# A gated cross-attention block with experts: the third layer's query stack loaded from ScalarE's queue

## The chip, the cores and the metric

The kernel runs on one NeuronCore of a Trainium2 chip. The metric is the device time of one execution in microseconds. Engines are named as in the profile: PE is TensorE (PEld its weight loads), DVE is VectorE, ACT is ScalarE, POOL is GpSimd, SP is SyncE. SPq and ACTq are the instruction queues of SP and ACT, which issue DMAs, compute register values and check semaphores.

## What is computed

The reference is a block of four parts over x (32 batches of 256 tokens by 256 features), each added to x with a gate:

```python
x = x + tanh(g_xattn[0]) * cross_attention_0(layernorm(x), ctx, mask)
x = x + tanh(g_ffn[0])   * recurrent_cell(layernorm(x))
x = x + tanh(g_xattn[1]) * cross_attention_1(layernorm(x), ctx, group_prob, mask)
x = x + tanh(g_ffn[1])   * (self_attention(layernorm(x)) + top2_of_8_experts(layernorm(x)))
```

Attention has 16 heads of 16 features. The last line is the one that matters here: softmax of q k / 4 over 256 keys, and beside it eight experts (256 by 256), of which the two with the largest gate count:

```python
attn = softmax(einsum('bqhd,bkhd->bhqk', q, k) / sqrt(16))
attn_out = einsum('bhqk,bkhd->bqhd', attn, v)
moe_out = einsum('bsef,bse->bsf', einsum('bsd,edf->bsef', x, W_experts) + b_experts, combine)
return attn_out + moe_out
```

## The kernel before

The kernel goes through three layers (L = 0, 1, 2): the first cross attention with the recurrent cell of the second part in it, the second cross attention, and the self attention with experts. Each layer is a software pipeline over the 32 batches. A step t handles attention of batch m = t, preparation of batch n = t + 1 (normalising, projecting queries and keys), output of batch l = t - 1 and the loading of batch p = t + 2. Each engine has its own program, written out by hand for one step and repeated by `steps` (line 326), mostly in a loop over two steps. Semaphores (`Signal`, line 36) order the engines against each other; an engine's own instructions run in the order in which they stand.

The matmuls are in fp32 split into a high and a low part. So that one matmul over 96 rows makes three products of two heads, queries and keys of a batch are stored to memory (`q_d`, `k_d`) in both parts and loaded again in another arrangement: `q_stack` and `k_stack`, each [128 partitions, 2 slots, ...], a slot for a batch. Each stack of a batch takes six DMAs of 128 KB, each to 16 partitions, in rows of 1 KB.

On SP, a step of the third layer (`body`, line 429) stores the two query parts, then the two key parts, then runs `load_stacks` (line 412): it waits until all four stores of batch n have landed (`parts_stored`) and until the scores that used this slot before are made, and issues six query loads and six key loads. Behind these stands the store of the output y.

A third-layer step on PE has two phases. In the first, 16 units `tops` (line 1218) make scores of queries by keys, from which DVE takes row maxima; between them stand projections and experts. The first unit waits for all 12 loads (`stack_loaded`). In the second, `probabilities` (line 1308), 16 units u = 0 to 15 make the scores again the other way round (`stacked`, line 1259) in two PSUM banks that alternate, with half experts between them (`between`, line 1501) and, at odd u, the product of the probabilities with the values. ACT takes the exponential of each unit out of its bank (`exponential`, line 647), so PE waits ahead of unit u for the exponential of unit u - 2:

```python
if u >= 2:
    pe.wait_ge(probs_ready.sem, probs_ready.at(L, m, u - 1))      # line 1334
```

From u = 4 on an exponential has two waits: its scores, and the release of its buffer in `probs` (line 651).

On ACT, `experts_body` (line 722) begins with projections and experts, then moves the row shifts into `q_stack` with the one DMA that ACT issues in a step (`move_shifts`, line 668), and then runs the 16 exponentials; behind that of u = 2 stand the exponentials of the expert gate, behind those of u = 3 and 11 an expert's scaling, behind that of u = 14 a copy.

Of the kernel before, what the change touches and what calls it, by code (L numbers as in the profile page):

```python
# [7 lines left out]
F32 = mybir.dt.float32  # L8
# [14 lines left out]
HD = D // H  # L23
# [53 lines left out]
def flamingo_block(nc, io, out, B):  # L77
    ctx = ExitStack()
    with ctx:
        def sb(name, shape, dt=F32):  # L80
            return ctx.enter_context(nc.sbuf_tensor(name, shape, dt))
# [4 lines left out]
        def signal(name, *per):  # L86
            return Signal(sem(name), per, B)
# [6 lines left out]
        q_d = [nc.dram_tensor(f"q_d{L}", [B, 2, D, S], F32, kind="Internal").ap() for L in range(3)]  # L94
        k_d = [nc.dram_tensor(f"k_d{L}", [B, 2, D, S2 if L < 2 else S], F32, kind="Internal").ap() for L in range(3)]
# [62 lines left out]
        q_stack = sb("q_stack", [P, 2, PAIRS, S], F32R)  # L158
# [4 lines left out]
        k_stack = sb("k_stack", [P, 2, PAIRS, 2, S], F32R)  # L163
# [76 lines left out]
        parts_stored = signal("parts_stored", 64, 64, 64)  # L240
        stack_loaded = signal("stack_loaded", 192, 192, 192)
# [31 lines left out]
        scores_made = signal("scores_made", *NU)  # L273
# [40 lines left out]
        KN = [S2, S2, S]  # L314

        def tokens(ap):
            return ap.rearrange("(t p) d -> p t d", p=P)
# [8 lines left out]
        def steps(eng, L, body):  # L326

            def step(t, slot):
                def within(b):
                    return b if not isinstance(b, int) or 0 <= b < B else None  # L330
                body(slot, within(t), within(t + 1), within(t - 1), within(t - 2) if L == 0 else None, within(t + 2),
                     t + L * STEPS + 2)

            for t in range(-2, FIRST[L]):
                step(t, t % 2)
            with eng.Fori(FIRST[L], B - 3, 2) as t:
                step(t, 0)
                step(t + 1, 1)
            for t in range(B - 2, B + 2):
                step(t, t % 2)  # L340

        def layer_end(eng, L):

            eng.drain().then_inc(layer_done, 1)
            eng.wait_ge(layer_done, 5 * (L + 1))
# [41 lines left out]
        def load_rounds(eng, L, only=None):  # L387
            for i, (of, (loads, _)) in enumerate(numbered):
# [4 lines left out]
                for at, pitch, lo, src, *lane in loads:  # L393
# [3 lines left out]
                    dst = dst.rearrange("p (k o) -> p k o", k=chunks)  # L397
                    eng.dma_start(dst[:, :, lo:lo + width], src).then_inc(stage_in[i % 2], 16)

        block = ctx.enter_context(nc.Block())  # L400

        @block.sync
        def _(sp):
            for dst, src in first:
                sp.dma_start(dst, src).then_inc(first_in, 16)

            def store_parts(L, n, part, hl, ready, dst, N):
                sp.wait_ge(ready.sem, ready.at(L, n))
                sp.dma_start(dst[n, part].rearrange("(m p) t -> p m t", p=P),
                             hl[:, part, :, 0:N].bitcast(F32)).then_inc(parts_stored.sem, 16)  # L410

            def load_stacks(L, slot, n):

                sp.wait_ge(parts_stored.sem, parts_stored.at(L, n))
                sp.wait_ge(scores_made.sem, scores_made.at(L, n - 2))
                for stack, src, order in ((q_stack, q_d[L], (0, 0, 1)), (k_stack, k_d[L], (0, 1, 0))):
                    for par in range(2):
                        for i, part in enumerate(order):
                            rows = slice((3 * par + i) * HD, (3 * par + i + 1) * HD)
                            dst = stack[rows, slot] if stack is q_stack else stack[rows, slot, :, par, 0:KN[L]]  # L420
                            sp.dma_start(dst.bitcast(F32),  # L421
                                         src[n, part].rearrange("(j a d) t -> a d j t", a=2, d=HD)[par])\
                              .then_inc(stack_loaded.sem, 16)

            def store_y(L, l):
                sp.wait_ge(y_ready.sem, y_ready.at(L, l))
                sp.dma_start(tokens([x1_d, x3_d, out][L][l]), y[:]).then_inc(y_stored.sem, 16)

            def body(L, slot, m, n, l, r, p):
                if n is not None:  # L430
                    for part, ready in ((0, qh_ready), (1, ql_ready)):
                        store_parts(L, n, part, qhl, ready, q_d[L], S)
                if n is not None:
                    for part, ready in ((0, kh_ready), (1, kl_ready)):
                        store_parts(L, n, part, khl, ready, k_d[L], KN[L])
                    load_stacks(L, 1 - slot, n)
                if L == 1 and p is not None:
                    sp.wait_ge(x2_ready.sem, x2_ready.at(1, p))
                    sp.dma_start(tokens(x2_d[p]), x2[:]).then_inc(x2_stored.sem, 16)
                if l is not None:  # L440
                    store_y(L, l)
                if r is not None:
                    sp.wait_ge(hx_ready.sem, hx_ready.at(0, r))
                    sp.dma_start(tokens(hx_d[r]), hx[:]).then_inc(hx_stored.sem, 16)

            for L in range(3):
                steps(sp, L, lambda slot, m, n, l, r, p, number: body(L, slot, m, n, l, r, p))

                sp.wait_ge(y_stored.sem, y_stored.at(L, B - 1))
                if L == 0:  # L450
                    sp.wait_ge(hx_stored.sem, hx_stored.at(0, B - 1))
                if L == 1:
                    sp.wait_ge(x2_stored.sem, x2_stored.at(1, B - 1))
                if L < 2:
                    layer_end(sp, L)
# [157 lines left out]
        def _(act):  # L613
# [9 lines left out]
            def high(L, n, made, ready, part, bk, b, N):  # L623

                act.wait_ge(made.sem, made.at(L, n))
                act.wait_ge(parts_stored.sem, parts_stored.at(L, n - 1))
                for k in range(KT):
                    act.activation(part[:, 0, k, 0:N], work[:, bk, k * S:k * S + N], ACT.Identity,  # L628
                                   bias=col[f"{b}{L}"][:, k:k + 1]).then_inc(ready.sem, 1)
# [92 lines left out]
            def experts_body(L, slot, m, n, l, r, p):  # L722
                if n is not None:
                    act.wait_ge(xt_made.sem, xt_made.at(2, n))
                    act.wait_ge(exp_made.sem, exp_made.at(2, n - 2))
                    act.activation(turned_parts[:, 1 - slot, 0], work[:, 0, :], ACT.Copy).then_inc(xt_ready.sem, 1)
                if m is not None:
                    expert(slot, m, 0, 0)
                    expert(slot, m, 0, 1)
                if n is not None:  # L730
                    high(2, n, q_made, qh_ready, qhl, 1, "bq", S)
                if m is not None:
                    expert(slot, m, 1, 0)
                if n is not None:
                    high(2, n, k_made, kh_ready, khl, 0, "bk", S)
                if m is not None:
                    expert(slot, m, 1, 1)
                    shifts_turned(2, m)
                    move_shifts(slot, m)
                for u in range(16):  # L740
                    if m is not None:
                        exponential(2, m, u)
                        if u in (3, 11):
                            expert(slot, m, 2 + u // 11, 1)
                    if n is not None and u == 2:
                        act.wait_ge(logits_ready.sem, logits_ready.at(2, n))
                        for t in range(QT):
                            act.activation(ge[:, t, :], lg[:, t, :], ACT.Exp, bias=nmx[:, t:t + 1],
                                           accum_out=gsum[:, t:t + 1]).then_inc(gexp_ready.sem, 1)
                    if n is not None and u == 14:  # L750
                        act.wait_ge(comb_t_made.sem, comb_t_made.at(2, n))
                        act.activation(comb_t[:], work[0:3 * 32, 1, 0:S], ACT.Copy).then_inc(comb_t_ready.sem, 1)
                if m is not None:
                    attended_turned(2, m)
                if n is not None:

                    act.wait_ge(ebias_made.sem, ebias_made.at(2, n))
                    act.wait_ge(exp_read.sem, exp_read.at(2, n - 1))
                    act.wait_ge(exp_summed.sem, exp_summed.at(2, n - 1))
                    act.activation(ebias, work[:, 1, :], ACT.Copy).then_inc(ebias_ready.sem, 1)  # L760
# [820 lines left out]
```

## Time and profile before

| | |
|---|---|
| median of 3 runs | 3095.12 us (3090.06 to 3097.81) |
| the profiled execution | 3094.41 us, its span 3092.5 us |
| busy: PE, PEld | 2754.9 us (89%), 2121.7 us (69%) |
| busy: DVE, ACT, POOL | 65%, 41%, 34% |
| third layer | about 1943 us to the end |
| granted TensorE clock, mean | 0.978 |

Busy is the time in which an engine had an instruction under way. The mean granted clock is taken over the span; half speed is 1.2 GHz, full speed 2.4 GHz. The stretches at half speed lie at the beginnings of the layers. Times in rows count from the start of the span.

### The profile page before, as it was taken

What the parts mean: (1) busy time and instruction counts of PE and PEld (TensorE: products, weight loads), DVE (VectorE), ACT (ScalarE), POOL (GpSimd) and SP (SyncE); (2) the same over time, 40 slices, a digit from 0 to 9 for tenths busy, and PEclk for the clock granted to TensorE, in tenths of its full rate; (3) what the DMA queues carried; (4) which work ended last, traced back from release to release, by engine and by line L of the source; (5) the groups of instructions that cost most, each with busy time, mean ns of one, the idle gap of its engine ahead of it and who ended that gap; (6) DMA issues with size and microseconds to landing.
All of it is one profiled execution on the core that took longest, in us unless ns stands there. A gap on an engine that the chain in (4) does not pass through costs nothing.

```text
span 3092.5 us, 63605 instructions
## 1 busy us (share of the span) xinstructions
PE 2754.9 (89%) x19784; PEld 2121.7 (69%) x19784; DVE 2018.3 (65%) x4484; ACT 1267.6 (41%) x2724; POOL 1038.5 (34%) x1176
## 2 busy tenths in 40 slices
PE   2899899899899866999999999499999999999998
PEld 2677787787777754776776776366766676666765
DVE  4666656656656635777777776466666666666665
ACT  1333333333333322343343343155555555555554
POOL 2233433433433334444444442122222222222221
PEclk8999999999999988999999999699999999999999
DMA  5554454554454406777778775455455545655562
GB/s 139 109 107 93 105 109 92 105 105 96 103 105 97 82 28 130 166 160 158 164 161 162 162 159 112 97 103 109 89 103 103 105 92 103 106 100 96 103 104 58
DMA packets 350829, 346.31 MB, mean 112 GB/s; under 512 B 119112, under 2 KB 328176, under 8 KB 350640
## 3 DMA queue, kind: packets, MB, share of 16 engines
q1 hardware_dynamic: 316528, 250.53, 44.7%
q0 software_dynamic: 30288, 92.08, 10.6%
q10 hardware_dynamic: 3952, 2.93, 0.4%
q8 instruction: 34, 0.56, 0.1%
q14 instruction: 27, 0.22, 0.0%
HBM read 219.56 MB, written 124.78 MB: 111 GB/s over the span
## 4 chain that ended last, share of the span: by engine, by line
PE 72%; DVE 13%; issue 8%; DMA 3%; ACT 2%; POOL 2%; SPq 1%; DVEq 0%; ACTq 0%; POOLq 0%
PE score L1122 25%; PE dense L1122 20%; PE work L1122 13%; PE o_ps L1122 10%; DVE top L856 6%; DVE qhl L831 2%; PE work L1134 2%; DMA k_stack<-k_d 1%; PE dense L1360 1%; SPq L421 1%; DVE score L883 1%; PE work L1252 1%; DVE xn L823 1%; ACT probs L652 1%; ACT att_n L718 1%
## 5 line engine op out<-in xcount | busy, mean ns | idle before, releaser
L652 ACT ACTIVATE probs<-score 120x512 f32<-120x512 f32 (+1 forms) x1024 | 601.6, 599 | 765.1 <-PE score L1122 756.3
L856 DVE TENSOR_REDUCE top<-score 128x4 f32<-128x480 f32 (+1 forms) x1024 | 660.7, 669 | 367.9 <-PE score L1122 359.4
L1122 PE MATMUL score<-k_stack,q_stack 96*128 96x240 f32 (+1 forms) x1536 | 485.3, 390 | 32.6 <-DVE top L856 20.7
L1122 PE MATMUL dense<-parts_w,turned_parts 128*128 128x512 f32 (+1 forms) x1920 | 490.6, 375 | 0.5 <-DVE att L905 0.5
L1122 PE MATMUL score<-q_stack,k_stack 96*120 96x256 f32 (+1 forms) x2048 | 442.8, 304 | 1.0 <-ACT shift_t L666 0.5
L1122 PEld LDWEIGHTS score<-q_stack,k_stack 96*120 96x120 f32 (+1 forms) x2048 | 318.6, 185 | 139.8 <-issue 78.6
L883 DVE TENSOR_SCALAR score<-score 120x512 f32<-120x512 f32 x256 | 175.5, 697 | 325.6 <-PE score L1122 325.5
L1122 PEld LDWEIGHTS score<-k_stack,q_stack 96*128 96x128 f32 x1536 | 298.0, 196 | 108.7 <-DVE top L856 63.7
L1122 PEld LDWEIGHTS dense<-parts_w,turned_parts 128*128 128x128 f32 x1920 | 325.2, 189 | 57.1 <-issue 13.0
L1122 PE MATMUL dense<-turned_parts,parts_w 128*128 128x256 f32 x2304 | 311.2, 285 | 7.5 <-POOL turned_parts L503 7.5
L1122 PE MATMUL score<-shift_t,sel 128*120 128x256 f32 x1024 | 300.2, 375 | 0.0
L1122 PEld LDWEIGHTS dense<-turned_parts,parts_w 128*128 128x128 f32 x2304 | 290.8, 190 | 9.9 <-issue 4.2
L1122 PE MATMUL score<-mask_q,identb 128*128 128x480 bf16 x512 | 195.1, 381 | 91.8 <-DVE top L856 62.6
L893 DVE TENSOR_TENSOR by_layer<-probs,prob_k 120x512 f32<-120x512 f32 x256 | 208.0, 827 | 104.9 <-ACT probs L652 103.4
L561 POOL TENSOR_TENSOR rstd<-var_eps,neg_half 128x2 f32<-128x2 f32 x96 | 80.6, 839 | 561.2 <-DVE var_eps L819 561.2
L1122 PE MATMUL o_ps<-probs,vx 128*32 128x256 f32 (+1 forms) x3072 | 245.4, 391 | 0.4
L1122 PE MATMUL score<-mask_k,identb 120*120 120x512 bf16 x512 | 199.3, 389 | 8.9 <-DVE score L883 6.4
L628 ACT ACTIVATE qhl<-work,col_bq 128x256 fp32r<-128x256 f32 x192 | 80.4, 470 | 294.3 <-PE work L1122 294.3
L1122 PEld LDWEIGHTS score<-shift_t,sel 128*120 128x120 f32 x1024 | 187.9, 184 | 17.7
L1122 PEld LDWEIGHTS score<-mask_q,identb 128*128 128x128 bf16 x512 | 49.7, 97 | 168.8 <-DVE top L856 103.4
L660 ACT ACTIVATE att_t<-o_ps 128x512 f32<-128x512 f32 x192 | 104.2, 594 | 89.9 <-PE o_ps L1122 89.9
L628 ACT ACTIVATE khl<-work,col_bk 128x120 fp32r<-128x120 f32 (+1 forms) x192 | 65.9, 394 | 165.8 <-PE work L1122 165.7
(168 smaller groups left out, 4396.8 us busy)
## 6 DMA issues: line engine op xcount, KB each, us to landing
q_stack<-q_d SPq DMA_DIRECT2D x576, 128.0 KB, 4.7
q_d<-qhl SPq DMA_DIRECT2D x192, 256.0 KB, 2.2
k_stack<-k_d SPq DMA_DIRECT2D x192, 128.0 KB, 7.6
k_stack<-k_d SPq DMA_DIRECT2D x384, 60.0 KB, 6.0
x_d<-y SPq DMA_DIRECT2D x64, 256.0 KB, 2.2
x_in<-x_d POOLq DMA_DIRECT2D x64, 256.0 KB, 4.9
x_res<-x_d POOLq DMA_DIRECT2D x64, 256.0 KB, 3.3
k_d<-khl SPq DMA_DIRECT2D x64, 256.0 KB, 2.1
```

The costliest lines, as they stand in the source:

```text
L421: sp.dma_start(dst.bitcast(F32), src[n, part].rearrange("(j a d) t -> a d j t", a=2, d=HD)[par])\
L561: pool.tensor_tensor(rstd[:], var_eps[:], neg_half[:], ALU.pow).then_inc(rstd_ready.sem, 1)
L628: act.activation(part[:, 0, k, 0:N], work[:, bk, k * S:k * S + N], ACT.Identity, bias=col[f"{b}{L}"][:, k:k + 1]).then_inc(ready.sem, 1)
L652: act.activation(probs[0:KQ[L], u % NPR, :], score[0:KQ[L], u % 2, :], ACT.Exp, scale=SCALE)\
L660: act.activation(att_t[:, 2 * g:2 * g + 2, :], o_ps[:, g, :], ACT.Copy).then_inc(att_t_ready.sem, 1)
L718: ins = act.activation(dst, dense[:, t, a * D:(a + 1) * D], ACT.Copy, scale=comb[:, slot, t, e:e + 1])
L831: dve.scalar_tensor_tensor(part[:, 1, k, 0:N], work[:, bk, k * S:k * S + N], col[f"{b}{L}"][:, k:k + 1], part[:, 0, k, 0:N].bitcast(F32), ...
L856: dve.tensor_reduce(top[:, t, heads * j:heads * (j + 1)], score[:, u % 2, 0:heads * keys].rearrange("p (h k) -> p h k", h=heads), AX.X, AL ...
L883: dve.tensor_scalar(score[0:S2, u % 2, :], score[0:S2, u % 2, :], CLIP, -CLIP, ALU.min, ALU.max).then_inc(clipped.sem, 1)
L893: dve.tensor_tensor(probs_g[0:S2, u % NPR, :].rearrange("p (a q) -> p a q", a=2), probs[0:S2, u % NPR, :].rearrange("p (a q) -> p a q", a= ...
L1122: return pe.matmul(dst, lhs, rhs, start=start, stop=stop, skip_group_check=True)
L1134: ins = pe.transpose(dst[:, k * S + t * P:k * S + (t + 1) * P], src[:, t, k * P:(k + 1) * P], ident[:])
```

## The change

In the third layer, the six loads of the query stack leave `load_stacks` on SP. ACT issues them, behind its exponential of u = 4, after the same two waits that SP had. SP goes on to issue the six key loads, behind the same two waits. The loads go to the same slot and count on the same semaphore. In the first two layers SP issues all twelve as before. In the first step of the layer, in which there is no batch m, ACT has no exponentials and comes to the loads after those of the expert gate.

```diff
+        def load_parts(eng, L, slot, n, stack, src, order):
+
+            for par in range(2):
+                for i, part in enumerate(order):
+                    rows = slice((3 * par + i) * HD, (3 * par + i + 1) * HD)
+                    dst = stack[rows, slot] if stack is q_stack else stack[rows, slot, :, par, 0:KN[L]]
+                    eng.dma_start(dst.bitcast(F32), src[n, part].rearrange("(j a d) t -> a d j t", a=2, d=HD)[par])\
+                       .then_inc(stack_loaded.sem, 16)
...
                 sp.wait_ge(parts_stored.sem, parts_stored.at(L, n))
                 sp.wait_ge(scores_made.sem, scores_made.at(L, n - 2))
-                for stack, src, order in ((q_stack, q_d[L], (0, 0, 1)), (k_stack, k_d[L], (0, 1, 0))):
-                    for par in range(2):
-                        for i, part in enumerate(order):
-                            rows = slice((3 * par + i) * HD, (3 * par + i + 1) * HD)
-                            dst = stack[rows, slot] if stack is q_stack else stack[rows, slot, :, par, 0:KN[L]]
-                            sp.dma_start(dst.bitcast(F32),
-                                         src[n, part].rearrange("(j a d) t -> a d j t", a=2, d=HD)[par])\
-                              .then_inc(stack_loaded.sem, 16)
+                if L < 2:
+                    load_parts(sp, L, slot, n, q_stack, q_d[L], (0, 0, 1))
+                load_parts(sp, L, slot, n, k_stack, k_d[L], (0, 1, 0))
...
+                    if n is not None and u == 4:
+                        act.wait_ge(parts_stored.sem, parts_stored.at(2, n))
+                        act.wait_ge(scores_made.sem, scores_made.at(2, n - 2))
+                        load_parts(act, 2, 1 - slot, n, q_stack, q_d[2], (0, 0, 1))
                     if n is not None and u == 14:
```

## Rows read from the trace of the kernel before

**Rows 1.** The page: busy time, share of the span, instructions of each engine.
```profile
PE 2754.9 (89%) x19784; PEld 2121.7 (69%) x19784; DVE 2018.3 (65%) x4484; ACT 1267.6 (41%) x2724; POOL 1038.5 (34%) x1176
```

**Rows 2.** Stretches: length, busy PE PEld DVE ACT POOL (count), clock, DMA share, GB/s.
```profile
2404.00:2438.00 34.00, 32.73 (x218) 23.68 (x214) 23.09 (x56) 18.41 (x42) 8.56 (x8) 1.00 0.51 101
```

**Rows 3.** Waits, 2300 to 2900 us: who waited for whom, total us, times, longest.
```profile
PEld score L1122 <- ACT probs L652: 16.8, 51, 0.4
```

**Rows 4.** Timeline of SP, start and length: query loads, first, one and last step.
```profile
2012.51 2.71 SPq L421 DMA_DIRECT2D q_stack<-q_d  x6
...
2421.82 2.78 SPq L421 DMA_DIRECT2D q_stack<-q_d  x6
...
3035.98 2.71 SPq L421 DMA_DIRECT2D q_stack<-q_d  x6
```

**Rows 5.** The tile k_stack, 1940 us to the end: PE's waits, us and times.
```profile
  PE score L1122: 8.4, 1
```

**Rows 6.** Timeline of ACT in one step: exponentials of u = 4, 5 and 6.
```profile
2427.53 1.10 ACT L652 ACTIVATE probs<-score 128x512 f32<-128x512 f32 x2
2428.95 0.60 ACT L652 ACTIVATE probs<-score 128x512 f32<-128x512 f32 x1 [0.32 <-PE score L1122]
```

**Rows 7.** ACT's queue, same step, by line: ns min/median/max, first and last start.
```profile
L651 ACTq EVENT_SEMAPHORE  x1: 17/17/17, 2426.6 to 2426.6; - x1
...
L648 ACTq ALU_OP  x1: 35/35/35, 2427.0 to 2427.0; - x1
...
L651 ACTq EVENT_SEMAPHORE  x1: 17/17/17, 2427.1 to 2427.1; - x1
...
L648 ACTq ALU_OP  x1: 35/35/35, 2429.0 to 2429.0; - x1
```

**Rows 8.** Timeline of PE: scores of u = 6, 7, 8, and next step's first.
```profile
2428.41 0.50 PE L1122 MATMUL score<-q_stack,k_stack 100*128 100x256 f32 x2
...
2429.45 0.40 PE L1122 MATMUL score<-q_stack,k_stack 100*128 100x256 f32 x2
...
2430.34 0.51 PE L1122 MATMUL score<-q_stack,k_stack 100*128 100x256 f32 x2
...
2438.20 0.73 PE L1122 MATMUL score<-k_stack,q_stack 96*128 96x512 f32 x2
```

**Rows 9.** DMA issues by line (ns), and ACT's timeline at the program's start.
```profile
L421 SPq DMA_DIRECT2D q_stack<-q_d x6: 317/366/381, 2421.8 to 2424.3; - x6
...
L671 ACTq DMA_DIRECT2D q_stack<-shift_t x18: 642/644/645, 2317.4 to 2897.6; - x18
...
L405 SPq DMA_DIRECT2D w_wq<-in_wq x1: 424/424/424, 1.3 to 1.3; - x1
...
L615 ACTq DMA_DIRECT2D w_wq<-in_wq x1: 474/474/474, 1.4 to 1.4; - x1
...
12.22 0.50 ACTq L615 DMA_DIRECT2D earlier<-in_earlier  x1
12.75 1.28 ACT L617 ACT_TABLE_LOAD   x1 [12.75 <-issue]
```

**Rows 10.** Stretches as in rows 2, at the end of the step.
```profile
2434.00:2436.00 2.00, 2.00 (x24) 1.21 (x16) 0.00 (x0) 2.00 (x5) 1.90 (x3) 1.00 0.94 314
2436.00:2438.00 2.00, 2.00 (x22) 0.91 (x20) 0.00 (x0) 1.41 (x4) 0.76 (x1) 1.00 0.00 0
```

**Rows 11.** The fill of the third layer: SP's timeline, and a stretch.
```profile
1978.51 2.71 SPq L421 DMA_DIRECT2D q_stack<-q_d  x6
...
1984.00:1993.00 9.00, 0.61 (x2) 0.32 (x2) 0.73 (x2) 0.60 (x1) 1.38 (x2) 0.50 1.10 129
```

**Rows 12.** Stretches with gaps of PE in the first layer, and behind one.
```profile
449.90:453.00 3.10, 1.18 (x10) 1.07 (x10) 3.00 (x8) 1.11 (x3) 2.22 (x4) 1.00 0.35 116
...
1103.00:1107.20 4.20, 0.18 (x2) 0.03 (x1) 0.69 (x1) 0.60 (x1) 3.77 (x4) 0.98 0.00 0
1107.20:1110.00 2.80, 2.80 (x13) 2.80 (x14) 0.00 (x0) 0.00 (x0) 0.00 (x0) 0.50 0.00 0
```

## The prediction, made before the change was run

> **What bounds the kernel now.** I read the page first: PE is busy 89% of the span, ACT 41% [rows 1]. The change touches the third layer alone, so next come the stretches by stage: one step of that layer, 2404 to 2438 us, has PE busy 32.73 of 34.00 us at granted clock 1.00, ACT 18.41 [rows 2]. A step is 34.12 us: SP's group of six query loads stands 31 times from 2012.51 to 3035.98, 30 periods [rows 4]. So PE sets the step, and anything that makes PE wait lengthens it by as much. Then the waits of the layer: between 2300 and 2900 us PE's weight loads wait 16.8 us in 51 cases for ACT's exponentials, 0.4 us at most [rows 3]. For the key stack PE waited once in the whole layer, 8.4 us, and that is the fill [rows 5]. The moved loads therefore land on time today, and SP, which issues them, is on nobody's path.
>
> How tight ACT is where the loads go in is the question, so I read the two engines' timelines there. u=4's exponential starts at 2427.53, u=5's right behind it, the pair lasting 1.10 to 2428.63 [rows 6]. PE needs the bank of u=5 for the scores of u=7 (line 1334), which start at 2429.45 [rows 8]. From the end of u=5 to that start are 0.82 us. That is the slack ACT has here.
>
> **The change, part by part.**
>
> *SP loses six issues.* Six take 2.78 us, 2421.82 to 2424.60 [rows 4]. The key loads and the store of y behind them move up by that much. In a steady step nobody waits for the key loads [rows 5], and the store is further from any reader: worth 0, covered by PE's own 34 us of work.
>
> *ACT gains six issues, each of 31 steps.* (n and m both set: steps 0 to 30; the last step has no n.) The two waits ahead of them are met: SP passes the same two by 2421.82 [rows 4], over 5 us before ACT gets there, so they hold nothing. What costs is that the issues stand in ACT's queue ahead of the exponential of u=5, and behind that stand all later ones.
>
> When can the first leave? ACT's queue does the register work for u=5's exponential at 2427.0 and its semaphore check at 2427.1, while u=4's starts only at 2427.53 [rows 6, 7]: the queue runs ahead of the engine, but only until the scores of the exponential before it are there. After u=6's exponential starts at 2428.95 [rows 6] the next register work follows at 2429.0 [rows 7], not earlier. So the added waits and issues begin at 2427.0, half a microsecond before u=4's exponential itself. With the register work of two waits, about 0.2 by the 0.1 between the two rows [rows 7], the first issue leaves at 2427.2.
>
> What does an issue hold? The nearest row is the same transfer on SP: 317 to 381 ns each, 2.78 us for six with the register moves between [rows 4, 9]. ACT has issued the same weight load as SP at the program's start: 474 ns against 424, a ratio of 1.12 [rows 9]. So six on ACT hold 2.78 to 3.11 us; I take 2.95. The bounds lie further out: below, six of the shortest, 0.317 and a gap of 0.10 (2.78/6 less the median 0.366), 2.50 us; above, ACT's only issue inside the loop, 644 ns [rows 9], with the same gap, 4.46 us. I stay near SP's row, since that is the same shape and size; the 644 ns belong to a 32 KB move between SBUF tiles. That the engine is really held: at the start ACT's table load begins at 12.75, after the last issue (12.22 for 0.50) has ended [rows 9].
>
> Then the chain to PE: queue free at 2427.2 + 2.95 = 2430.15; register work, check and dispatch of u=5's exponential 0.15 [rows 7]; 0.60 for it, 0.05 to PE (from the end of a score pair, 2428.91, to its exponential at 2428.95 it is 0.04), and 0.10 because a pair right behind a wait takes 0.50 where one with its weights loaded ahead takes 0.40 [rows 6, 8]. Scores of u=7 are thus effective from 2431.05 in place of 2429.45: **PE stalls 1.60 us**. The other slots hold: u=6's exponential follows u=5's by 0.5, and its bank is wanted 0.9 after the scores of u=7 (2430.34 against 2429.45 [rows 8]); from there ACT waits for PE again, as before. So the stall is not recovered in the step, and it comes once in each: 31 x 1.60 = 50 us. At the low bound (2.50) the stall is 1.15 and the sum 36, at the high one (4.46) 3.11 and 96.
>
> *The loads start later.* Queries now leave at 2427.2 to 2430.15 in place of 2421.82 to 2424.60. The DMA engines don't care about the order: their share is still 0.94 in 2434 to 2436 and 0.00 in 2436 to 2438 [rows 10], so they work without a break until about 2436 and the total stays the same; the key loads take the early place. The next step's first scores come at 2438.20 [rows 8], and now 1.60 later. Cover: some 2 us and the stall. If that cover were gone, PE would wait for the last landing; I cost it at 0.
>
> *The fill.* The loads of batch 0 are issued after ACT's small exponentials, about 1980, beside SP's keys, which go at 1978.51 in place of 2.8 us later [rows 11]. At most that issue time comes back, once; but the DMA share is 1.10 all through 1984 to 1993 [rows 11], so the transfers and not the issue set the landing: 0, bound -2.8.
>
> The Trainium skill (Perfetto Trace Analysis, DVE / Act Engine Instruction) says that an ACT instruction waits for its semaphore in a queue of its own while the sequencer goes on to the next. By that rule the issues would leave before the scores of u=4 are there; the register work at 2429.0 right behind u=6's start speaks against it here. It is the second rival below.
>
> **Sum.** The profiled execution took 3094.41 us with a span of 3092.5, 0.7 us under the median of 3095.12. 3094.4 + 50 - 0 = **3144 us**, 1.6% slower.
>
> **Rivals.**
>
> *Not slower: the issue doesn't hold what is behind it.* Place: between the exponentials of u=4 and u=5. It decides at a hold of 1.35 us for the six (u=5's exponential has to start by 2428.70, less 0.15 and 2427.2), 0.22 each; under that nothing reaches PE, and the fill's 0 to 2.8 us are all that is left: 3092 to 3094. For it speaks that the queue runs ahead [rows 6, 7]; against it the issue rows, none of them under 317 ns, and the table load that waited [rows 9].
>
> *The issues leave earlier than the register work shows.* If the queue goes past u=4's exponential before its scores are there, the first issue leaves where u=4's own check stands, 2426.6 [rows 7], 0.4 us sooner. The stall is 1.20, the sum 37: 3131.
>
> *ACT's issue is as dear as its shift move.* 644 ns and a gap: 4.46 us of hold, stall 3.11: 3094 + 96 = 3190. Against it: the shape, and the start of the program [rows 9].
>
> *The clock falls behind the stall.* In the first layer PE stood 1.92 of 3.10 us from 449.9 on, and the granted clock stayed 1.00; behind the 4.02 us before 1107.2 it was 0.50, the 1.2 GHz level, for at least 2.8 us [rows 12], some 1.4 us lost. At 1.60 us of stall I expect none; if it fell in each step, 31 x 1.4 = 43 more: 3187.
>
> *A new wait for the stacks* at the next step's first scores: needs the last query load to land 9.7 us after its issue at 2430.15, and gives 31 times what it is over; a microsecond would be 31 us, 3175.
>
> **How the numbers follow.** What this kernel's measurement can tell from no change is about 0.3%, 9 us, or 0.3 us of stall a step. Forecast with its own spread of hold (2.5 to 3.4 us, stall 1.15 to 2.05: 3130 to 3158) 0.63. Earlier issue 0.10 (3131). Not slower 0.11, of which faster by over 0.3% 0.02, for nothing in the fill is that large, and the rest within. Dear issue 0.07, clock 0.05, new wait 0.04. So slower 0.89, same 0.09, faster 0.02. The range leaves out the not slower case and the top of the dear ones: 3115 to 3182; it reaches from below the low bound of the hold (3130), and halfway to the not slower case, into the two upper rivals (3187 and 3190).
>
> **What would show it.** In the profile after: six issues on ACT's queue behind u=4's exponential, 0.36 to 0.42 us each, spanning about 2.9; u=5's exponential some 2.8 us after u=4's in place of 0.5; a PE gap of about 1.5 us ahead of the scores of u=7, ended by ACT's exponential, 31 times; a step of 35.7 us; granted clock 1.00 there; no new wait for the stacks. Issues under 0.25 us, or exponentials that go on between them, would make me wrong toward 3094; a PE gap of over 2.5 us, or stretches at half clock, toward 3190.

## The result, and the profile after

The kernel after takes a median of **3149.42 us** (4 runs, 3144.48 to 3155.49), the one before, on the same chip, 3095.18 us. The ratio is 1.0178, with a 95% interval of 1.0154 to 1.0202: slower by 54 us. The forecast was 3144 us, with a range of 3115 to 3182. The profiled execution took 3152.37 us with a span of 3150.6, some 3 us above its median; the two profiled spans lie 58.1 us apart.

The page after, first the busy times, then the chain that ended last by engine and by line:

```profile
PE 2772.3 (88%) x19784; PEld 2125.0 (67%) x19784; DVE 2018.9 (64%) x4484; ACT 1269.3 (40%) x2724; POOL 1040.5 (33%) x1176
...
PE 67%; DVE 13%; issue 9%; ACT 4%; ACTq 3%; DMA 2%; POOL 1%; SPq 1%; DVEq 0%; POOLq 0%
```

No engine has noticeably more to do than in [rows 1]: PE has 17 us more, ACT 2. So the 58 us of span are mostly waiting. ACT's queue is on the chain with 3%, and 31 holds of 2.84 us (a hold is the time from the first of the six issues to the end of the last, read below) would be 88 us. That is more than the change costs: a chain counts the whole hold, also the part that lay in ACT's slack before.

One step of the third layer on ACT and its queue, from the timeline (start, length, what; idle before and its releaser in brackets):

```profile
2417.85 0.33 ACTq L406 DMA_DIRECT2D q_stack<-q_d  x1
2418.10 0.62 ACT L656 ACTIVATE probs<-score 128x512 f32<-128x512 f32 x1
2418.27 2.42 ACTq L406 DMA_DIRECT2D q_stack<-q_d  x5
2420.86 1.79 ACT L656 ACTIVATE probs<-score 128x512 f32<-128x512 f32 x3 [2.14 <-issue]
```

The exponential at 2418.10 is that of u = 4, the one at 2420.86 that of u = 5, which stood right behind it in [rows 6]. Between the first issue at 2417.85 and the end of the sixth at 2420.69 are 2.84 us. The idle time is put down to "issue": nothing that ACT needs is missing, its queue is busy. The same step on PE:

```profile
2417.03 0.50 PE L1130 MATMUL score<-q_stack,k_stack 100*128 100x256 f32 x2
2417.38 0.87 PE L1130 MATMUL dense<-parts_w,turned_parts 128*128 128x512 f32 x3
2418.08 0.40 PE L1130 MATMUL score<-q_stack,k_stack 100*128 100x256 f32 x2
...
2419.32 0.86 PE L1130 MATMUL dense<-parts_w,turned_parts 128*128 128x512 f32 x3
2421.51 0.51 PE L1130 MATMUL score<-q_stack,k_stack 100*128 100x256 f32 x2 [1.33 <-ACT probs L656]
...
2430.39 0.73 PE L1130 MATMUL score<-k_stack,q_stack 96*128 96x512 f32 x2
```

These are the scores of u = 4, 5 and 7, with a half expert ahead of the second and the third, and last the first scores of the next step. Those of u = 7 wait for the exponential of u = 5, which ends at 2421.46. The gap shows as 1.33 us but costs more: the scores of u = 5 begin 0.70 after the experts ahead of them (2417.38 to 2418.08), although those are drawn 0.87 long. Without the wait u = 7 would have begun at 2419.32 + 0.70 = 2420.02; it begins at 2421.51, 1.49 later, and its pair takes 0.51 in place of 0.40: 1.6 us. The same in the step's length, from SP's timeline, at its key loads, in two steps far apart:

```profile
2162.26 2.78 SPq L406 DMA_DIRECT2D k_stack<-k_d  x6
...
3091.44 2.72 SPq L406 DMA_DIRECT2D k_stack<-k_d  x6
```

From the first to the last of these are 26 steps: 929.18 us, 35.74 each. Before it was 34.12 over the layer ([rows 4]) and 34.13 over the same 26 steps. The difference is 1.61 us. The waits between 2300 and 2900 us show who paid it (total us, times, longest); [rows 3] shows the first line as it was before:

```profile
PEld score L1130 <- ACT probs L656: 46.7, 68, 1.8
...
ACT probs L656 <- issue: 36.3, 17, 2.2
PE score L1130 <- ACT probs L656: 22.5, 17, 1.4
```

The last two lines are new, 17 times in 17 steps. No line for the stacks has come in here. The loads by line in the same stretch (ns min/median/max, first and last start), and stretches behind the stall, with granted clock, DMA share and GB/s at the end:

```profile
L406 SPq DMA_DIRECT2D k_stack<-k_d x102: 316/366/381, 2305.2 to 2879.5; - x102
L406 ACTq DMA_DIRECT2D q_stack<-q_d x102: 322/355/424, 2310.7 to 2885.1; - x102
```

```profile
2422.00:2430.00 8.00, 8.00 (x71) 4.74 (x74) 1.19 (x4) 6.05 (x12) 4.05 (x4) 1.00 0.85 122
...
2426.00:2428.00 2.00, 2.00 (x23) 1.07 (x16) 0.00 (x0) 2.00 (x5) 0.59 (x1) 1.00 0.96 200
2428.00:2430.00 2.00, 2.00 (x18) 1.05 (x22) 0.00 (x0) 1.58 (x4) 0.69 (x1) 1.00 0.12 39
```

The clock stays at 1.00, the 2.4 GHz level, behind this stall. The transfers run at a share of 0.96 until 2428 and are done soon after, over 2 us ahead of the next step's first scores at 2430.39: [rows 10] had 0.94, 0.00 and the same 2 us.

**Where the 58 us are.** 31 steps of 1.61 (unrounded 1.614) are 50.0. The others lie at the ends of the layer. Periods of the first steps, each read from one step's exponentials of the gate (line 752) to the next's, the gap of PE ahead of u = 7, and the granted clock in the microseconds behind it:

```
from      period before  period after  gap of PE   clock behind
step 0    34.16          39.87         2.51        0.51
step 1    34.12          35.42         1.03        1.00
step 2    34.11          37.55         1.68        0.53
step 3    34.19          37.53         1.63        0.54
26 more   34.13          35.74         1.30-1.35   1.00
step 30   -              -             2.31        1.00
```

The first four together are 13.8 us longer than before, 7.3 more than 4 x 1.61. Step 30 adds 1.0, and step 0 begins 0.3 earlier (its exponentials of the gate stand at 2015.82, before at 2016.11): 50.0 + 7.3 + 1.0 - 0.3 = 58.0 of 58.1. The gaps of steps 0, 2 and 30 on PE:

```profile
2022.16 0.80 PE L1130 MATMUL score<-q_stack,k_stack 100*128 100x256 f32 x2 [2.51 <-ACT probs L656]
2096.62 0.50 PE L1130 MATMUL score<-q_stack,k_stack 100*128 100x256 f32 x2 [1.68 <-ACT probs L656]
3101.68 0.51 PE L1130 MATMUL score<-q_stack,k_stack 100*128 100x256 f32 x2 [2.31 <-ACT probs L656]
```

They follow the holds. In steps 0 and 30 one of the six issues is very long, and the hold is 4.29 and 4.10 us; in steps 2 and 3 it is 3.17 and 3.16, and in the 26 others 2.80 to 2.88. In step 1 it is 2.83, but the first issue left 0.47 us ahead of the exponential of u = 4 in place of 0.25, so the gap is shorter. Steps 0, 1 and 30 stand outside the loop of `steps`, and steps 2 and 3 are its first pass. In steps 0, 2 and 3 PE runs at half clock behind its gap:

```profile
L406 ACTq DMA_DIRECT2D q_stack<-q_d x186: 318/361/1913, 2017.1 to 3100.5; - x186
```

```profile
2022.00:2029.00 7.00, 6.84 (x30) 4.29 (x31) 0.32 (x1) 2.98 (x6) 2.75 (x3) 0.51 0.75 124
2096.90:2100.30 3.40, 3.40 (x17) 2.12 (x16) 1.09 (x3) 1.35 (x3) 2.28 (x3) 0.53 1.16 129
2134.40:2137.80 3.40, 3.40 (x17) 2.10 (x16) 1.10 (x3) 1.36 (x3) 2.32 (x3) 0.54 1.12 199
...
3101.00:3103.00 2.00, 1.32 (x12) 0.77 (x13) 0.00 (x0) 1.68 (x3) 0.00 (x0) 1.00 1.09 195
```

At half speed those three stretches lose 7.00 x 0.49 + 3.40 x 0.47 + 3.40 x 0.46 = 6.6 us at most, and the gaps of the first four steps are together 1.5 longer than four usual ones: that covers the 7.3.

### The profile page after: what moved, and what is told of

The parts are those of the page before. It is cut to its first block, busy times and chain, and to the rows that moved or that the text cites. A ratio compares the mean times of both kernels' runs of the same rounds, so it can differ in the third digit from the quotient of the medians.

```text
span 3150.6 us, 63779 instructions
## 1 busy us (share of the span) xinstructions
PE 2772.3 (88%) x19784; PEld 2125.0 (67%) x19784; DVE 2018.9 (64%) x4484; ACT 1269.3 (40%) x2724; POOL 1040.5 (33%) x1176
## 3 DMA queue, kind: packets, MB, share of 16 engines
q1 hardware_dynamic: 288880, 225.35, 36.3%
## 4 chain that ended last, share of the span: by engine, by line
PE 67%; DVE 13%; issue 9%; ACT 4%; ACTq 3%; DMA 2%; POOL 1%; SPq 1%; DVEq 0%; POOLq 0%
PE score L1130 24%; PE dense L1130 17%; PE work L1130 13%; PE o_ps L1130 9%; DVE top L864 6%; ACTq L406 3%; ACT probs L656 2%; DVE qhl L839 2%; PE work L1142 1%; PE dense L1368 1%; DVE score L891 1%; PE work L1260 1%; DVE by_layer L901 1%; DVE xn L831 1%; ACT att_n L722 1%
## 5 line engine op out<-in xcount | busy, mean ns | idle before, releaser
L1130 PE MATMUL score<-q_stack,k_stack 96*120 96x256 f32 (+1 forms) x2048 | 449.4, 307 | 44.6 <-ACT probs L656 44.0
L1130 PE MATMUL work<-w_wo,att_n 128*128 128x256 f32 x512 | 133.0, 383 | 0.7 <-ACT att_n L680 0.7
```

Of the source, the lines that this page charges most:

```text
L1130: return pe.matmul(dst, lhs, rhs, start=start, stop=stop, skip_group_check=True)
```

## The experiments

The theory: ACT's queue is occupied by each issue, about 0.47 us with what lies between two of them; PE has 0.82 us of slack there, and what goes beyond it delays PE in every step. Rivals: the two waits that came along do it; the later landing of the query loads does it; SP's shorter queue matters in either direction; the hold costs the same at any place. Each diff below is against the kernel after.

### e1_waits_only: the waits on ACT, the loads on SP

```diff
-                if L < 2:
-                    load_parts(sp, L, slot, n, q_stack, q_d[L], (0, 0, 1))
+                load_parts(sp, L, slot, n, q_stack, q_d[L], (0, 0, 1))
...
                         act.wait_ge(scores_made.sem, scores_made.at(2, n - 2))
-                        load_parts(act, 2, 1 - slot, n, q_stack, q_d[2], (0, 0, 1))
```

> Only the two waits stay on ACT behind the exponential of u=4; SP issues all twelve loads as before. If the issues are what holds ACT: the waits are long met, some 0.2 us of queue work disappears in the 0.8 us of slack, 3095 us, no gap of PE at u=7. If it is the waits that hold ACT's queue: about 1.6 us a step, 3145.

Measured: 3093.16 us against 3093.20 before, ratio 0.9999 (0.9990 to 1.0009). ACT's timeline has the pair of u = 4 and u = 5 together, as in [rows 6]:

```profile
2424.30 1.10 ACT L655 ACTIVATE probs<-score 128x512 f32<-128x512 f32 x2
```

The waits are met when ACT reaches them and cost nothing that can be seen. What costs is the issues.

### e3_one_each: one query load behind each of u = 4 to 9

```diff
                         act.wait_ge(scores_made.sem, scores_made.at(2, n - 2))
-                        load_parts(act, 2, 1 - slot, n, q_stack, q_d[2], (0, 0, 1))
+                    if n is not None and 4 <= u < 10:
+                        load_parts(act, 2, 1 - slot, n, q_stack, q_d[2], (0, 0, 1), (u - 4,))
```

The waits stay at u = 4. In this and the next two, `load_parts` takes a list of the loads to issue.

> All six query loads on ACT, one behind each exponential of u=4 to 9. If the block of six in a row is the cause: 0.47 us at a time fits in the time ACT waits for scores, no gap of PE, 3092 to 3098. If every issue on ACT costs PE its time, or if late landing is the cause (the last issue is then some 2 us later than in the change): 3149 or more, with a wait for the stacks at the next step's first scores.

Measured: 3094.62 us against 3093.20, ratio 1.0001 (0.9991 to 1.0011). ACT issues all six, and the exponentials stand where they stood:

```profile
2388.81 0.33 ACTq L408 DMA_DIRECT2D q_stack<-q_d  x1
2389.06 1.10 ACT L658 ACTIVATE probs<-score 128x512 f32<-128x512 f32 x2
...
2390.48 0.60 ACT L658 ACTIVATE probs<-score 128x512 f32<-128x512 f32 x1 [0.32 <-PE score L1133]
2390.61 0.32 ACTq L408 DMA_DIRECT2D q_stack<-q_d  x1
```

This separates most. The same six issues are on ACT, SP has the same six less, and the last load leaves 2.2 us later than in the kernel after (5.0 us from the first issue to the last one's end, against 2.84); nothing of the 54 us is left. So neither ACT's total work nor the later landing costs, and SP's relief earns nothing. A single issue of 0.32 us fits beside an exponential and the 0.32 us in which ACT waits for PE ahead of the next; six together don't.

The 2.8 us taken from SP are worth nothing here, for in each step SP stands some 19 us waiting for the queries that it stores (334.5 us in 18 waits between 2300 and 2900 us of e3). The Trainium skill (DMA: Bandwidth & Descriptors, Issuing engines are not separate DMA queues) says that issuing from several engines at once saves only the sequencer's time for the issue. This case's trace agrees: those 2.8 us of issuing are all that SP is spared.

### e2_three: three query loads on ACT, three on SP

```diff
-                if L < 2:
-                    load_parts(sp, L, slot, n, q_stack, q_d[L], (0, 0, 1))
+                load_parts(sp, L, slot, n, q_stack, q_d[L], (0, 0, 1), range(6) if L < 2 else range(3, 6))
...
-                        load_parts(act, 2, 1 - slot, n, q_stack, q_d[2], (0, 0, 1))
+                        load_parts(act, 2, 1 - slot, n, q_stack, q_d[2], (0, 0, 1), range(3))
```

> Three of the six query loads on ACT behind u=4, the other three on SP. If ACT's hold is the cause, the first 1.2 to 1.3 us of it are free: three issues hold 1.42 in place of 2.84, so of the 1.61 us a step some 0.2 stay, 3095 to 3102. If it is the loads that go over ACT's queue (their landing, two queues at once), half of the 54 us stays: 3122.

Measured: 3100.16 us against 3093.20, ratio 1.0024 (1.0014 to 1.0035), 7 us slower. ACT's timeline, and PE's at u = 7:

```profile
2395.22 0.33 ACTq L408 DMA_DIRECT2D q_stack<-q_d  x1
2395.47 0.62 ACT L657 ACTIVATE probs<-score 128x512 f32<-128x512 f32 x1
2395.64 0.92 ACTq L408 DMA_DIRECT2D q_stack<-q_d  x2
2396.72 1.79 ACT L657 ACTIVATE probs<-score 128x512 f32<-128x512 f32 x3 [0.63 <-PE o_ps L1131]
```

```profile
2397.39 0.48 PE L1131 MATMUL score<-q_stack,k_stack 100*128 100x256 f32 x2
```

Three hold 1.34 us here, 1.31 to 1.39 in the loop but for its first pass; the prediction had PE's slack run out at 1.35. PE has no gap, but the pair of u = 7 takes 0.48 in place of the 0.40 of [rows 8]: its weights are loaded late. Between 2300 and 2900 us PE's weight loads wait for ACT's exponentials 69 times, 22.7 us in all, against 51 times and 16.8 us in [rows 3]. A step takes 34.2 to 34.4 us. The slack thus ends about where it was read.

### e4_nine: six query and three key loads on ACT

```diff
-                load_parts(sp, L, slot, n, k_stack, k_d[L], (0, 1, 0))
+                load_parts(sp, L, slot, n, k_stack, k_d[L], (0, 1, 0), range(6) if L < 2 else range(3))
...
                         load_parts(act, 2, 1 - slot, n, q_stack, q_d[2], (0, 0, 1))
+                        load_parts(act, 2, 1 - slot, n, k_stack, k_d[2], (0, 1, 0), range(3, 6))
```

> Nine loads on ACT behind u=4 (six of queries, three of keys), three of keys on SP. If the hold is the cause and has no more cover: 3 x 0.47 = 1.41 us more a step, so 3.02 us a step, 94 us, and a gap of PE of 2.7 us ahead of the scores of u=7: 3189 us with the clock at full speed. If the clock falls behind gaps of that length, some 1.7 us more in each step: up to 3242. If the 1.6 us are a fixed cost of changing over to ACT's queue: 3149 again.

Measured: 3251.35 us against 3093.20, ratio 1.0506 (1.0488 to 1.0523), 158 us slower, above the top of what was expected. ACT and its queue; PE at u = 7; the stretch behind that:

```profile
2414.02 0.33 ACTq L408 DMA_DIRECT2D q_stack<-q_d  x1
2414.26 0.61 ACT L658 ACTIVATE probs<-score 128x512 f32<-128x512 f32 x1
2414.45 2.42 ACTq L408 DMA_DIRECT2D q_stack<-q_d  x5
2416.96 1.36 ACTq L408 DMA_DIRECT2D k_stack<-k_d  x3
2418.48 1.09 ACT L658 ACTIVATE probs<-score 128x512 f32<-128x512 f32 x2 [3.61 <-issue]
```

```profile
2419.13 0.79 PE L1133 MATMUL score<-q_stack,k_stack 100*128 100x256 f32 x2 [2.80 <-ACT probs L658]
```

```profile
2419.00:2425.00 6.00, 5.87 (x28) 3.51 (x29) 0.40 (x2) 2.36 (x5) 2.76 (x3) 0.50 1.17 124
```

From the exponential of u = 4 to that of u = 5 are 4.22 us, against 2.76 with six loads and 1.25 with three: 0.49 and 0.50 a load, the hold in a straight line. PE's gap grew by 1.47. But 31 x (1.61 + 1.47) is 95 us, and 158 were measured. The other 63 are some 2 a step. They come with the clock: behind this gap it was at 0.50, the 1.2 GHz level, for 6 us, by which 3 are lost at most. Over 2300 to 2900 us its mean is 0.93, at most 2.7 us of a step of 39.2, which leaves room for the 2. No run holds the gap and changes the clock alone, so this part is worked out, not shown by itself. In the kernel after, behind 1.33 us, the clock stayed at 1.00.

### e5_ahead: six query loads ahead of u = 0

```diff
+                if n is not None:
+                    act.wait_ge(parts_stored.sem, parts_stored.at(2, n))
+                    act.wait_ge(scores_made.sem, scores_made.at(2, n - 2))
+                    load_parts(act, 2, 1 - slot, n, q_stack, q_d[2], (0, 0, 1))
...
-                    if n is not None and u == 4:
-                        act.wait_ge(parts_stored.sem, parts_stored.at(2, n))
-                        act.wait_ge(scores_made.sem, scores_made.at(2, n - 2))
-                        load_parts(act, 2, 1 - slot, n, q_stack, q_d[2], (0, 0, 1))
```

The added lines stand ahead of the loop over u.

> All six query loads on ACT ahead of the exponential of u=0, where ACT stands 4 us waiting for the first scores. The stores are there 2 us before those scores end, so ACT issues for 2.85 us and comes to u=0 some 1.0 us late; the scores of u=2 have about 0.1 us of slack on that. If the hold against the slack of the place decides: a stall of 0.9 to 1.1 us a step ahead of the scores of u=2, 3123 to 3130 us, no gap at u=7. If the place doesn't matter: 3149.

Measured: 3126.07 us against 3094.65, ratio 1.0105 (1.0088 to 1.0122), 31 us slower. ACT, and PE at the scores of u = 2:

```profile
2401.32 2.83 ACTq L406 DMA_DIRECT2D q_stack<-q_d  x6
2404.26 1.79 ACT L656 ACTIVATE probs<-score 128x512 f32<-128x512 f32 x3 [4.94 <-PE score L1130]
```

```profile
2402.92 0.40 PE L1130 MATMUL score<-q_stack,k_stack 100*128 100x256 f32 x2
...
2404.91 0.50 PE L1130 MATMUL score<-q_stack,k_stack 100*128 100x256 f32 x2 [0.66 <-ACT probs L656]
```

The hold is the same, 2.83 us, but most of it lies in ACT's idle time ahead of the first scores. Those are made by 2403.32, and the exponential, which would follow 0.04 later, starts 0.9 later. A step takes 35.0 to 35.1 us, 0.92 more, and 31 x 0.92 is 28.5 of the 31 us; steps 2 and 3 are longer, 36.3 and 36.6. The price of an issue is set by its place, not by itself.

### e6_u12: six query loads behind u = 12

```diff
-                    if n is not None and u == 4:
+                    if n is not None and u == 12:
```

> All six query loads on ACT behind the exponential of u=12. u=13 has almost no slack there, so the hold alone gives a stall of some 2.4 us a step ahead of the scores of u=15: 3169 us. If the landing is a second limit that the change only just keeps clear of, the last load lands some 4.7 us after its issue, about 1.7 us after the next step's first scores could start, and PE waits there for q_stack too: 3222, and up to 3275 if the clock falls behind such gaps.

Measured: 3300.12 us against 3094.65, ratio 1.0666 (1.0647 to 1.0686), 205 us slower, again above the top of what was expected. PE's waits between 2300 and 2900 us, its timeline behind the loads, and the stretch behind its first wait:

```profile
PE score L1130 <- ACT probs L656: 36.3, 15, 2.5
...
PE score L1130 <- DMA q_stack<-q_d: 12.6, 14, 2.3
```

```profile
2438.83 0.80 PE L1130 MATMUL score<-q_stack,k_stack 100*128 100x256 f32 x2 [2.42 <-ACT probs L656]
...
2443.06 1.22 PE L1130 MATMUL score<-k_stack,q_stack 96*128 96x512 f32 x2 [0.68 <-DMA q_stack<-q_d]
```

```profile
2439.00:2448.00 9.00, 8.32 (x34) 5.21 (x35) 2.68 (x5) 3.31 (x7) 0.00 (x0) 0.50 0.31 37
```

Here two rivals of the prediction appear that did not come at u = 4: a wait for the stacks at the next step's first scores, 14 times, and a clock at half behind the stall. Of 6.6 us a step, 3.3 are these two waits (36.3 + 12.6 over the 14.7 steps of 40.7 us in 600). That the rest is the clock is worked out, not tried alone: 9 us at half lose 4.5, of which some would have been waiting.

None of these kernels is measurably faster than the one before.

## Why the prediction was right, and where it missed

**What bounds, and SP's part.** PE sets the step, and a stall of PE lengthens it in full: 1.61 us in each of 26 steps. SP's six issues were worth 0, as said: e3 has the same relief and the time of before. The two waits hold nothing: e1.

**Where the first issue leaves.** Predicted at 0.33 us ahead of the exponential of u = 4, measured 0.25 in the step shown (2417.85 and 2418.10), 0.46 to 0.47 in steps 0, 1 and 30. The earlier-issue rival needed over 0.9. It is out: the issue comes 0.3 after the scores of u = 4 (2417.03 and 0.50), and in e3, where ACT waits for PE, 0.13 after the exponential has started (2390.48, 2390.61). By the rule of the Trainium skill (Perfetto Trace Analysis, DVE / Act Engine Instruction), under which the sequencer goes on while an instruction waits in its queue, the issue could have left ahead of those scores. The rows agree with half of it: the queue runs ahead of an exponential that waits for the engine, at 2417.85, but in none of them ahead of one that waits for its scores.

**The hold.** Predicted 2.95 us, measured 2.84. The factor 1.12 over SP's issue that was taken from the program's start is not there: ACT's median is 355 ns, SP's 366. The low end of the two (2.78) was nearer. As the issue left 0.08 later than predicted, the queue came free 2.59 us after the start of u = 4's exponential; predicted were 2.62. So two small misses cancel. The dear issue (644 ns) is out.

**The chain to PE.** From the free queue to the exponential 0.17 us (predicted 0.15), then 0.60, 0.05 to PE, and a pair of 0.51 in place of 0.40: each as in the sum. The slack of 0.82 us, by which the hold decides at 1.35, is confirmed by e2, where holds of 1.31 to 1.39 cost 0.16 us a step on average. Stall: 1.60 predicted, 1.61 measured; 50 us of 31 steps in both. "Not slower" is out by e2, e4 and the kernel itself: in the loop a load holds the queue 0.45 to 0.5 us.

**The landing.** No wait for the stacks came, and the cover of some 2 us at the end of the step is still there. That this cover was needed is shown by e6, where the last issue ends only 5 us ahead of the first scores and PE waits.

**The clock: missed.** The step that failed is "At 1.60 us of stall I expect none". For the 26 steps with a gap of 1.30 to 1.35 us it holds. But the prediction took all 31 stalls as equal. Three of the first four had longer gaps, 2.51, 1.68 and 1.63 us, and the clock fell behind each. As a drawn gap of 1.33 us is a stall of 1.61, these are stalls of some 1.9 to 2.8. The 6.6 us lost at half clock, the longer gaps themselves and step 30 make the 8 us by which the profiled execution lies above the forecast; the median lies 5 above it.

**Unequal issues: missed.** The prediction took one hold, 2.95 us, for every step. It was 4.29 and 4.10 us in steps 0 and 30, where one issue took 1.9 and 1.8 us, and 3.17 and 3.16 in steps 2 and 3. Such long issues stood in the profile of before, on SP early in the first layer, where they hurt nobody, in the queue's own rows by line:

```profile
L421 SPq DMA_DIRECT2D q_stack<-q_d x12: 341/432/1722, 74.0 to 100.4; - x12
```

Such a maximum would have put some 1.4 us more on a step (1.72 against the median of 0.37 in the third layer). Why single issues are long stays open; no run was made for it. SP has no issue under way from 2016 to 2022 us, so in step 0 its queue is not in the way.

**The fill.** Taken as 0, with 2.8 us at most to gain. PE's wait there went from 8.4 us ([rows 5]) to 6.98, but the experiments with six loads on ACT have 7.26 to 8.13. It is no more than 1.4 us once, and the sum doesn't feel it.

## What to carry to other kernels

A DMA issue is work of the engine that issues it. Before moving one, read the slack at the very place, from the end of the result that this engine makes there to the start of what consumes it, and count the issues that fit. Here one at each place costs nothing, six together cost 54 us, and six at a place with hardly any slack 205 us, a later landing and the clock included. A stall that repeats is to be priced twice: by its own length, and by what TensorE's clock does behind it.

## What the runs showed of the hardware that was not expected

**One stall can leave the clock at full speed or not.** Behind gaps of 1.33 us it stayed at 1.00 in each of 26 steps, behind 2.80 us (e4) and 2.42 us (e6) it was at 0.50. Between them the length of the gap doesn't decide alone: behind 2.31 us in step 30 it was 1.00, behind 1.63 in step 3 it was 0.54. What else decides is not shown. Even the same gap goes both ways. In the first layer PE stands 1.92 us ahead of 451.85 in the kernel after, as it did in [rows 12] of before, where the clock stayed at 1.00; stretches after and before:

```profile
452.00:455.00 3.00, 3.00 (x11) 2.55 (x10) 2.12 (x4) 0.38 (x1) 1.35 (x2) 0.50 0.38 100
```

```profile
452.00:455.00 3.00, 3.00 (x24) 2.87 (x22) 2.35 (x5) 0.37 (x1) 1.34 (x2) 1.00 0.39 104
```

The change doesn't touch this layer, so some 1.5 us between two executions of these kernels are the clock's alone.

**ACT issues these loads as fast as SP**: 355 ns against 366 at the median, and 0.32 where one stands alone (e3). So the 644 ns of ACT's shift move do not come from its engine alone; no run issued that move from another queue.
